# First graph convolution of a four-stage graph network, turned around: node parts held, pair matrix streamed

**Profiler page.** The page is one execution under the profiler, slowest core; times in us unless marked ns, Lnnn a source line. Parts: engine busy times, 40 slices in busy tenths (PEclk is TensorE's granted clock), DMA queues, the critical chain, the costliest instruction groups (busy, mean ns, idle before and its releaser), DMA issues. The chain is left out here.

```text
span 5314.7 us, 74518 instructions
## 1 busy us (share of the span) xinstructions
PE 2832.2 (53%) x18016; PEld 2296.4 (43%) x18017; DVE 3716.2 (70%) x6752; ACT 1709.7 (32%) x5096; POOL 3444.2 (65%) x3375
## 2 busy tenths in 40 slices
PE   4445578835555555267872355554542455454643
PEld 1233456624444444145561254444442344453533
DVE  5455554237777777444346699999998699999997
ACT  0055610001111111000000355656462265646563
POOL 4577735447777777445542777777772777777771
PEclk7655589956666666557886655655555656565555
DMA  2921050047777777420002222222211222222210
GB/s 62 230 88 56 1 152 2 1 126 210 211 219 220 223 216 211 139 101 4 1 1 42 60 51 52 47 54 44 56 34 30 66 47 52 47 56 47 52 39 16
DMA packets 470938, 447.15 MB, mean 84 GB/s; under 512 B 113194, under 2 KB 417773, under 8 KB 470268
## 3 DMA queue, kind: packets, MB, share of 16 engines
q1 hardware_dynamic: 230602, 228.00, 15.4%
q0 software_dynamic: 116768, 136.51, 11.9%
q10 hardware_dynamic: 123282, 79.08, 5.5%
HBM read 306.99 MB, written 136.34 MB: 83 GB/s over the span
## 5 line engine op out<-in xcount | busy, mean ns | idle before, releaser
L2335 POOL DMA_INDIRECT tg<-tab_d,tail_ids x1632 | 1701.6, 1043 | 532.0 <-issue 496.4
L446 POOL DMA_INDIRECT sorted_edges_d<-place_batch x784 | 813.3, 1037 | 611.3 <-issue 218.3
L2368 PE MATMUL acc<-msg,sum_hot 128*96 128x65 f32 x3264 | 547.0, 366 | 804.2 <-ACT msg L2442 655.6
L1583 POOL DMA_INDIRECT xg<-tab_d,src_i x784 | 769.4, 981 | 252.6 <-issue 237.3
L2368 PEld LDWEIGHTS acc<-msg,sum_hot 128*96 128x96 f32 x3264 | 529.4, 279 | 820.4 <-issue 820.4
L2360 PE MATMUL hr<-near_table,near_hot 128*128 x4896 | 635.1, 275 | 330.8 <-ACT pr L2415 240.1
L2360 PEld LDWEIGHTS hr<-near_table,near_hot 128*128 128x128 f16 x4896 | 503.0, 108 | 464.3 <-issue 358.2
L2415 ACT ACTIVATE pr<-hr 128x396 f32<-128x396 f32 x576 | 272.4, 481 | 426.1 <-PE hr L2360 424.0
L2429 ACT ACTIVATE msg<-tg,coef_b 128x64 f32<-128x64 f32 x1632 | 398.6, 336 | 2.6 <-DVEq L2849 2.6
L1597 PE MATMUL hq<-ex,sameU 128*128 128x128 f32 x1568 | 263.6, 345 | 227.1 <-DVEq L1702 190.9
L2666 DVE TENSOR_REDUCE scal<-prod 128x17 f32<-128x1088 f32 x288 | 370.5, 1286 | 9.8
(11 more groups left out here) (491 smaller groups left out, 5621.0 us busy)
## 6 DMA issues: line engine op xcount, KB each, us to landing
ex<-spread_d SPq DMA_DIRECT2D x112, 448.0 KB, 5.7
msg_d<-back ACTq DMA_DIRECT2D x112, 448.0 KB
near_hot<-head_row_d SPq DMA_DIRECT2D x96, 408.0 KB
tg<-tab_d,tail_ids POOLq DMA_INDIRECT x1632, 2.6
spread_d<-zeros ACTq DMA_DIRECT2D x28, 896.0 KB
spread_d<-zeros SPq DMA_DIRECT2D x28, 896.0 KB
idsU<-dst_short_d SPq DMA_DIRECT2D x112, 224.0 KB, 6.7
pairs_d<-pair_m SPq DMA_DIRECT2D x3, 4800.0 KB
```

The lines of the kernel that those rows point to most:

```text
L446: l.eng.indirect_dma_start(K.sorted_edges[:, :], bass.IndirectOffsetOnAxis(ap=K.batch[:, n % 2, 0, k:k + 1], axis=0), K.batch[:, n % 2, 1, ...
L1583: l.eng.indirect_dma_start(xg[j.c % ROWS][:, half * H + k, :], None, K.tab1, bass.IndirectOffsetOnAxis(ap=src_i[:, t:t + 1], axis=0)).then ...
L2335: e.indirect_dma_start(tg[:, u % TAILS * GQ + k, :], None, K.tab3, bass.IndirectOffsetOnAxis(ap=K.tail_ids[:, u * GQ + k:u * GQ + k + 1], ...
L2368: ins = e.matmul(sums[:, bass.ds(at[k], D + 1)], sum_hot[u % 2][:, k, :], msg[u % QN][:, k, :], start=False, stop=False, skip_group_check= ...
```

**Starting point.**

| | before |
|---|---|
| time, median of 3 (lowest to highest) | 5312.86 us (5308.31 to 5317.04) |
| profiled execution: time, span | 5316.47 us, 5314.7 us |
| busy: PE, DVE, ACT, POOL | 2832.2, 3716.2, 1709.7, 3444.2 us |
| first convolution, first to last VectorE work | 2358.55 to 2460.41 us |
| dense program behind it | 2461.75 to 2509.73 us |
| second convolution, first VectorE work | 2511.74 us |
| VectorE's idle time at the change of program, before 2358.55 and before 2511.74 | 2.08 and 2.00 us |

**Reference program.**

```python
def conv(h, W, b):
    hw = h @ W
    msg = hw[src] * norm                    # norm = dinv[src] * dinv[dst]
    return segment_sum(msg, dst, n) + b

x1 = relu(layer_norm(conv(x, W1, b1), g1, be1)) + (x @ Ws1 + bs1)     # 64 -> 128 features
x2 = relu(layer_norm(conv(x1, W2, b2), g2, be2)) + x1                 # 128 -> 128
x3 = conv(x2, W3, b3) + (x1 @ Ws2 + bs2)                              # 128 -> 64
```

**Patch.** The first convolution becomes a program of its own. TensorE now holds the nodes' parts as weights, once the first 128 of the 192 part columns (`pair_sums`) and once the last 64 (`third_sums`), and streams the pair matrix by chunks of 512 nodes, so that the sums come out with features on partitions. ScalarE copies both sums of a chunk to SBUF, and TensorE multiplies them by W1, which is loaded twice, to partitions 0 to 63 and 64 to 127: this one product adds the three parts and applies W1, and no transpose is needed. VectorE multiplies by `dinv`, adds the bias and sums the squares by chunks. The dense program behind it keeps only the inverse root and the skip product. The batches that GpSimd places are dealt out anew: two in the first convolution, none in the first dense program, three in the second convolution and one in the dense program behind that.

```diff
--- before.py
+++ after.py
@@ -1820,7 +1820,7 @@
         x = K.x[:, :, :]
         with ExitStack() as early:
             spare = early.enter_context(nc.sbuf_tensor(fresh("spare1"), [P, 1024 + 7 * P], F32))[:, :]
-            finish1(nc, K, W1, A, B1, B2, spare, dinv[:, :], t[:, :], [(w[0:D, :], W["W1"]), (bias[:, :], row_of(W["b1"]))])
+            finish1(nc, K, W1, A, B1, B2, spare, dinv[:, :], t[:, :], [(w[0:D, :], W["W1"]), (w[D:P, :], W["W1"]), (bias[:, :], row_of(W["b1"]))])
         shared = sb("shared", [P, NB * 3 * D], F32)
         B3 = shared[:, 0:NB * P].rearrange("p (b f) -> p b f", f=P)
         room = shared[:, NB * P:NB * P + 1024]
@@ -1884,25 +1884,108 @@
             v.wait_ge(l.sem, l.done())
             v.scalar_tensor_tensor(out[:, b:b + c, :], now, 0.0, skip[:, b:b + c, :], ALU.max, ALU.add).then_inc(l.sem, l.add(1))
 
-        conv(x, B2[:, :, R], B1[:, :, L], narrow, (20, 2), beside_first)
-        with Scope(nc) as s1:
-            rows = s1.sem(fresh("rows_centred"))
-            first = Job([(B1[:, :, L], w[0:D, :])], P, weighed=rows)
-            beside = Job([(x, ws1)], P)
-
-            def vector(l, d):
-                centred(l, w[0:D, :], rows, bias[:, :])
-                r = spread_out(l, d, first, 0, B2)
-                for m, (b, c) in enumerate(beside.spans):
-                    drained(l, d, len(first.spans) + m, B1, bs1)
-                    rescaled(l, B2, r, g1, be1, b, c, B1, B1)
+        flat = B1.rearrange("p b f -> p (b f)")
+        pair, third = ([flat[0:parts, (2 * j + n) * 512:(2 * j + n + 1) * 512] for n in range(2)] for j, parts in enumerate((P, D)))
+        squares = flat[:, 2048:2560].rearrange("p (b f) -> p b f", f=P)
+        chunks = [(c0, min(c0 + 512, PW)) for c0 in range(0, PW, 512)]
+        rest = B2[:, :, R]
+        with Scope(nc) as s0:
+            sem = lambda n: s0.sem(fresh(n))
+            pair_sums, third_sums, out_sums = ([s0.enter_context(nc.psum_tensor(fresh(f"{n}{k}"), [P, 512], F32)) for k in range(2)]
+                                               for n in ("pair_sums", "third_sums", "conv_sums"))
+            ready, spread, copied, summed, taken, rows, weights_in = (
+                sem(n) for n in ("parts_ready", "chunk_spread", "chunk_copied", "chunk_summed", "chunk_taken", "rows_centred", "weights_in"))
+
+            def tensor(l):
+                e = l.eng
+                seen = []
+
+                def part(n):
+                    c0, c1 = chunks[n]
+                    for k, (a0, a1) in enumerate(A.columns):
+                        if a0 < c1 and c0 < a1 and k not in seen:
+                            e.wait_ge(A.loaded[k], 16)
+                            e.sem_inc(l.sink, 1)
+                            seen.append(k)
+                    for b in range(NB):
+                        if n == 0 and b % FEW == 0:
+                            e.wait_ge(ready, b // FEW + 1)
+                            e.sem_inc(l.sink, 1)
+                        e.matmul(pair_sums[n % 2][:, 0:c1 - c0], narrow[:, b, 0:P], A.m[:, b, c0:c1], start=b == 0, stop=b == NB - 1)
+                        ins = e.matmul(third_sums[n % 2][0:D, 0:c1 - c0], narrow[:, b, P:P + D], A.m[:, b, c0:c1], start=b == 0, stop=b == NB - 1)
+                    ins.then_inc(spread, 1)
+
+                def out(n):
+                    c0, c1 = chunks[n]
+                    e.wait_ge(copied, 2 * (n + 1))
+                    e.sem_inc(l.sink, 1)
+                    if n == 0:
+                        e.wait_ge(rows, 1)
+                        e.sem_inc(l.sink, 1)
+                    if n >= 2:
+                        e.wait_ge(taken, n - 1)
+                        e.sem_inc(l.sink, 1)
+                    for c in range(c0, c1, P):
+                        m, at = min(P, c1 - c), slice(c - c0, min(c - c0 + P, c1 - c0))
+                        o = out_sums[n % 2][0:m, c - c0:c - c0 + P]
+                        e.matmul(o, pair[n % 2][:, at], w[:, :], start=True, stop=False)
+                        ins = e.matmul(o, third[n % 2][:, at], w[0:D, :], start=False, stop=True)
+                    ins.then_inc(summed, 1)
+                part(0)
+                for n in range(len(chunks)):
+                    if n + 1 < len(chunks):
+                        part(n + 1)
+                    out(n)
+
+            def scalar(l):
+                for n, (c0, c1) in enumerate(chunks):
+                    l.eng.wait_ge(spread, n + 1)
+                    l.eng.activation(pair[n % 2][:, 0:c1 - c0], pair_sums[n % 2][:, 0:c1 - c0], ACT.Copy).then_inc(copied, 1)
+                    l.eng.activation(third[n % 2][:, 0:c1 - c0], third_sums[n % 2][0:D, 0:c1 - c0], ACT.Copy).then_inc(copied, 1)
+
+            def vector(l):
                 v = l.eng
-                v.tensor_tensor(ends[:, 0:D], ends[:, 0:D], ends[:, D:P], ALU.add).then_inc(l.sem, l.add(1))
+                for b in range(0, NB, FEW):
+                    blocks = slice(b, b + FEW)
+                    A.split(l, scaled(x, rest)(l, blocks), rest, narrow, blocks)
+                    v.wait_ge(l.sem, l.done())
+                    v.sem_inc(ready, 1)
+                centred(l, w[:, :], rows, bias[:, :])
+                v.memset(B2[:, NB - 1, :], 0.0).then_inc(l.sem, l.add(1))
                 v.wait_ge(l.sem, l.done())
-                v.tensor_tensor(x, x, ends[:, 0:D].unsqueeze(1).to_broadcast([P, NB, D]), ALU.add).then_inc(l.sem, l.add(1))
+                for n, (c0, c1) in enumerate(chunks):
+                    v.wait_ge(summed, n + 1)
+                    for c in range(c0, c1, P):
+                        m, b = min(P, c1 - c), c // P
+                        v.scalar_tensor_tensor(B2[0:m, b, :], out_sums[n % 2][0:m, c - c0:c - c0 + P], dinv[0:m, b:b + 1], bias[0:m, :], ALU.mult, ALU.add).then_inc(l.sem, l.add(1))
+                    v.wait_ge(l.sem, l.done())
+                    v.sem_inc(taken, 1)
+                    spread_of(l, K, B2, squares, slice(c0 // P, -(-c1 // P)))
                 v.wait_ge(l.sem, l.done())
-            dense(nc, K, [first, beside], room, vector, batches=(22, 1))
-        conv(B1, B2, B2, broad, (23, 3), beside_second)
+
+            def sync(l):
+                for o, i in beside_first:
+                    l.eng.dma_start(o, i).then_inc(weights_in, 16)
+                queue_batches(l, K, 20, 2)
+                l.eng.wait_ge(weights_in, 16 * len(beside_first))
+
+            def gpsimd(l):
+                place_batches(l, K, 20, 2, spread, 9)
+            drive(nc, "conv1", dict(tensor=tensor, scalar=scalar, vector=vector, sync=sync, gpsimd=gpsimd))
+        beside = Job([(x, ws1)], P)
+
+        def skip_first(l, d):
+            v = l.eng
+            r = inverse_spread(l, K, P)
+            for m, (b, c) in enumerate(beside.spans):
+                drained(l, d, m, B1, bs1)
+                rescaled(l, B2, r, g1, be1, b, c, B1, B1)
+            v.tensor_tensor(ends[:, 0:D], ends[:, 0:D], ends[:, D:P], ALU.add).then_inc(l.sem, l.add(1))
+            v.wait_ge(l.sem, l.done())
+            v.tensor_tensor(x, x, ends[:, 0:D].unsqueeze(1).to_broadcast([P, NB, D]), ALU.add).then_inc(l.sem, l.add(1))
+            v.wait_ge(l.sem, l.done())
+        dense(nc, K, [beside], room, skip_first)
+        conv(B1, B2, B2, broad, (22, 3), beside_second)
         with ExitStack() as late:
             kept = late.enter_context(nc.psum_tensor(fresh("skip_sums"), [P, 4 * 512], F32))
             with Scope(nc) as s2:
@@ -1924,7 +2007,7 @@
                             drained(l, d, F + m - 2, B2[:, :, L])
                     for m in range(F - 2, F):
                         drained(l, d, F + m, B2[:, :, L])
-                dense(nc, K, [first, beside, second], room, vector)
+                dense(nc, K, [first, beside, second], room, vector, batches=(25, 1))
 
             def gathered(l, b):
                 o = unscaled(l, apart, b)
```

**Estimate beforehand.** TensorE was taken to bound the first convolution once its inputs are split, VectorE waiting; the terms put the first skip drain near 2459, not 2486.25, 27 us earlier, keeping 27 to 30 us: 5,285 us, range 5,273 to 5,299.

**Effect.** The kernel needs nearly the same time, 0.15% more.

The changed kernel takes 5318.44 us (median of 40 runs, 5311.1 to 5332.93) beside 5312.28 us before (40 runs, 5299.15 to 5318.67). The ratio is 1.0015, 95% interval 1.001 to 1.002: slower by 0.1 to 0.2% (the medians differ by 6.2 us), where 0.5% less time was forecast.

A forecast was written before the change was run, and what follows sets the result against it.

The forecast's parts named there:

- Cost of a wide matmul: First convolution: 300 matmuls 512 wide at 219 ns each, scaled from 164 ns at 384 wide, 65.7 us in all.
- The sum by terms: First convolution to first skip drain: first chunk ends near 2376, convolution and product by 2449, drain near 2459.
- Narrow last chunk: End of the first convolution: the 50 narrow matmuls of the last chunk cost some 4.5 us.
- Product with W1: First convolution's product, no longer needing transposes: 100 passes, an estimated 13 to 14 us at full clock.
- VectorE and the change of program: Behind the convolution: VectorE's last two chunks 4 us, change of program 2 us, first skip group or inverse root 4 us.
- Placements moved to a later program: Moving 28 placements to the third dense stage costs nothing, as GpSimd is not last there.
- The rival named in the prediction: Clock stays at half during wide matmuls: 438 ns each, about 155 us of TensorE, 5,350 us; chance of slower 0.03.

**Why the prediction was wrong.**

The prediction gave 5285 us (27 us less), from a sum by durations; the time went up by 6 us, from 5312.3 to 5318.4. The stage meant below runs from the beginning of the first convolution to that of the second: 153.2 us before and 167.35 us after. A chunk is 512 nodes, 50 wide matmuls; there are six, and a narrow one of 64 nodes.

- **Cost of a wide matmul: the step that failed.** The prediction took the 164 ns of the 384-wide matmuls of the second convolution, said that the weight load hides behind the stream, and scaled to 219 ns for 512 columns. In the changed kernel they cost 328 ns. The reason is that the change sends a 128-row, 128-column weight tile and a 128-row, 64-column one by turns, and at each change of tile size the load starts only with its matmul. With the same matmuls in the same number, grouped so that the size changes twice a chunk (ten times in the first), they cost 220 ns and the kernel took 5271.7 us beside 5309.8 us before; with the order kept, PSUM banks still alternating, and both tiles 128 columns wide it took 5271.5 us. This is the main cause of the measured outcome: without the changes of size in the wide and narrow matmuls the stage fell from 167 us to 128.1 and 126.1 us in these two runs, so they cost 39 to 41 us, more than the 27 us forecast as the gain. The 384-wide row had one tile size throughout, so it could not show it. The Trainium skill says, on the page TensorEngine Tiling (Array Packing), section Tiling Modes, Key Properties, that changing the tiling mode, as against the tile, drains the TensorE; the runs agree that the change of size is what costs, about 0.11 us each time. Whether the array empties first or only the weight load is held back was not separated.
- **The sum by terms.** From the beginning of the stage to the first group of the skip product that VectorE drains (reads out of PSUM) the prediction added up 100.5 us; the changed kernel took 142.5 us (2350.88 to 2493.39). The first chunk ended 20.8 us after the beginning in place of 17.5. The five other wide chunks took 82 us in place of 55, the narrow chunk 8.1 in place of 4.5, the product with W1 23.8 in place of 13.5, and what follows it 7.9 in place of 10. The wide matmuls are thus 30 of the 42 us by which the sum was short.
- **Narrow last chunk: mis-sized for the same reason.** 4.5 us were reckoned for its 50 matmuls of 64 columns; they took 8.1 us (0.13 us each while the clock was still full, and then it fell to half), and 1.7 us when grouped, at full clock. The last 20 passes of the product then ran at half clock as well, 7.1 us in place of the 4.1 that they took at full clock with the matmuls grouped.
- **Product with W1: mis-sized.** It was put at 13 to 14 us for 100 passes at full clock, 0.13 to 0.14 us each. They take 0.21 us at full clock, as weights of 128 and of 64 rows alternate, and 0.11 us with 128 rows throughout; with the rows equal, besides both tiles 128 columns wide, the stage took 117.2 us, another 8.9 us less.
- **VectorE and the change of program: right in kind, 2 us too high.** The last vector work, the change of program and the inverse root took about 8 us from the convolution's last matmul (2485.5) to the first drained group (2493.39); 10 had been reckoned. With the matmuls grouped, that group was drained 103.2 us after the stage's beginning, against 127.7 before: 24.5 us earlier, where the prediction had said 27. That it came so close is in part luck: the wide matmuls cost what was forecast there, but the product with W1 took 20.8 us where 13.5 had been reckoned, and the narrow chunk (1.7 in place of 4.5) and the work behind the product (8.4 in place of 10) made up for more than half of that excess.
- **Placements moved to a later program: right.** The prediction said that moving 28 of GpSimd's placements behind the second convolution costs nothing. The second convolution and the dense program behind it together take 180.9 us after and 181.3 before.
- **Left out: the additional load of W1, in the first layer.** In the profiled executions a 0.17 us VectorE instruction took 9.86 us beside GpSimd's additions before the change and 0.28 us after it, and the kernel before with this load alone took 5302.6 us beside 5309.8 us, ratio 0.9987 (0.9978 to 0.9997). How the load does that was not traced, and a profiled execution of another kernel with the load had the long instruction too.
- **Left out: what lies behind the stage.** In the profiled executions the changed kernel begins the stage 7.7 us earlier, takes 14.2 us more in it and 3.9 us less from the second convolution to the end, 2.6 us more in all; the medians differ by 6.2 us. The 3.9 us have no cause shown. From the second convolution to the end it is 2803 us in both profiled executions without the turned-around product and 2796 to 2799 us in all four with it. So the 38 us by which the kernel with grouped matmuls beat the one before (5271.7 beside 5309.8) are not the stage's alone, which gave 25.
- **The rival named in the prediction** was a clock at half during the wide matmuls. The granted clock was at half (1.2 GHz) for the first 3 us or so of them (0.50 from 2354 to 2357 us) and 1.00 (2.4 GHz) from 2360 to 2470 us, and it fell back to half only among the narrow matmuls near the end (0.68 as the mean of 2470 to 2480 us).

**What to carry to other kernels.**

Before a duration of a matmul is scaled to another kernel, compare not only widths and types but the sequence of weight tiles: here each change of the weight tile's columns between neighbours cost 0.11 us, half of a 512-wide stream, and each change of rows between float32 matmuls 0.19 us, and grouping equal tiles, or padding the small one to the large one's size, removed it. In the timeline it shows as weight loads that start with their matmul and not one matmul ahead. A turned-around product should be judged with its tiles made equal; this one was then worth 25 to 27 us in its stage of 153.2 us, and 36 with the small product's tiles equal too (that last run adds one part twice).

**What the runs showed of the hardware.**

- Loading 128 weight columns in place of 64 made the sequence faster, from 0.328 to 0.22 us a matmul, since all tiles were then equal.
- 50 matmuls of 64 columns took 1.7 us in groups of one tile size, 35 ns each, and 8.1 us by turns. In the latter case they took 0.13 us each at full clock (15 in 2 us), and the granted clock fell to half while the page put PE down as busy for 10.00 of 10 us.
- A VectorE instruction on 128x4 values took 9.86 us (9.60 in another run) where it had begun 0.37 us before a row of 25 GpSimd additions: it ended with the last of them, not with the first. It took 0.28 us where they had begun 0.19 us before it. The GPSIMD Engine Reference of the Trainium skill, section Specifications, says that GpSimd's SBUF interfaces are shared with VectorE, with contention for some kinds of VectorE instructions; the traces agree as far as the delay goes, and no run here shows whether the shared interfaces are the reason.
